# A fused four-layer graph kernel: the 512 wide activations made already turned, the degree scaling moved into K, and a new order of the work

## The chip, the cores and the metric

The kernel runs on the 8 cores of one Trainium2 chip. Each core gets 16 of the 128 graphs and all weights; no core talks to another. The time is that of the slowest core, in device microseconds, and the number that counts is the median of several runs.

## What is computed

Four graph layers in a row on `x` (128 graphs, 128 nodes, 256 features) with one adjacency `adj` per graph, each followed by a residual and a layer norm. Layer 1, the hypergraph convolution, is the one that the change rewrites:

```python
def hypergraph_conv(x, adj, W, b):
    H = (adj != 0).astype(x.dtype)
    w = adj.reshape(N, -1)[:, :C]
    xw = jnp.einsum('ncd,hd->nch', x, W)
    Dn = jnp.einsum('nce,ne->nc', H, w)
    Dn = jnp.where(Dn > 0, 1.0 / Dn, 0.0)
    Be = H.sum(axis=1)
    Be = jnp.where(Be > 0, 1.0 / Be, 0.0)
    m = Be[:, :, None] * jnp.einsum('nce,nch->neh', H, xw)
    out = Dn[:, :, None] * jnp.einsum('nce,neh->nch', H, m)
    return out + b
...
h = jax.nn.relu(hypergraph_conv(x, adj, W1, b1))    # 256 -> 512
h = layer_norm(h, gamma, beta)
y = hypergraph_conv(h, adj, W2, b2)                 # 512 -> 256
return y + x
...
x = _layernorm(x + L0(x, adj))   # three GCN layers
x = _layernorm(x + L1(x, adj))   # the above
x = _layernorm(x + L2(x, adj))   # attention-like row weights
x = _layernorm(x + L3(x, adj))   # three hops of a softmaxed adjacency
```

## The kernel before, in words

A core works on 8 pairs of graphs (`G = 2`, `PAIRS = 8`), nodes on the partitions. Every step of a pair (a few instructions on one engine) has a name, and five tables, `PE_PLAN`, `ACT_PLAN`, `DVE_PLAN`, `POOL_PLAN` and `SP_PLAN`, give each step a number for each of the 8 pairs. `in_order` sorts a table by these numbers, and each engine runs its steps in that order, whatever pair they belong to; only the order counts, the numbers are not used at run time. Engines hand over through semaphores (`after(eng, signal, pair)`). PE's results go to the 8 PSUM banks in turn (`take`): a step waits until the bank's use eight turns ago has been read (`read`). SP issues all DMAs in its own order.

Weights and activations of the dense products are split in a leading and a trailing part (`_hi`, `_lo`, type fp32r), and `mm3` makes three matmuls of each product. ACT makes the leading part by a copy (line 810), and DVE the trailing part by a subtraction (line 1030); for pairs 4 to 7 POOL makes two of them (`h1_lo`, `h2_lo`, lines 1310 and 1315). Transposes and the products with adjacency or K are plain fp32.

The steps of layer 1, per pair: `k` makes K (H·B·Hᵀ) and the degrees as a 129th column of `kdeg`; `deg_floor`, `deg_rec` and `degree` (DVE) make `deg_inv`. `kx` applies K to `x1`, turned (features on the partitions). `widen0` and `widen1`, one per graph, make the 512 wide rows: `kxT` is the stationary side, and `hyp_w1T` streams by 512 columns:

```python
def widen(g, p):
    bank = take(f"widen{g}", p)
    ...
    rows_by(bank[:, 0:DH], kxT[p], hyp_w1T, g).then_inc(widen_ps.sem, 1)
```

DVE's `h_pre` multiplies by `deg_inv` and adds the bias row (line 1099), ACT's `relu` follows in place (line 892), DVE's `stats_h` and `moments_lnh` measure the rows for the layer norm, PE's `turn_h0/1` transpose them (four 128x128 transposes a graph, line 700), ACT's `hT_hi` and DVE's `hT_lo` split them out of PSUM. `narrow0/1` multiply by the centred second weight `w2c`, `s0/1` (DVE, line 1118) scale by the norm's `rstd` that POOL's `root_h` makes, `mix0/1` (PE, line 715) apply K again, and `r1` (DVE) scales by `deg_inv` and adds the residual. The layer norm's shift is folded into `w2c`.

Later steps of a pair that are named below: `r2` (DVE, line 1164) adds the attention's result before norm 2; `x3T`, `x3T_lo`, `s_y2_0/1`, `y0`, `y1` are the products of layer 3; `hop1` (PE line 777, DVE line 1190) and `hop2` (PE line 783, DVE line 1203) its two hops; the last norm and the store end the pair. PE starts with 9 matmuls of the identity (`WARM_UP`, line 797) and has six steps `setup_fill0` to `5` of three such matmuls each (line 571); their results are not used. In the trace a plain fp32 matmul stands as two records, a transpose and an fp32r matmul as one.

Of the kernel before, what the change touches and what calls it, by code (L numbers as in the profile page):

```python
# [1426 lines left out]
```

## Time and profile before

| | |
|---|---|
| Time, median of 3 runs | 226.32 us (226.11 to 226.57) |
| The profiled execution | 225.47 us |
| Its span on the slowest core (core 3) | 223.7 us (all cores 222.6 to 223.7) |
| Granted TensorE clock, mean of a core | 0.994 to 1.000 |
| Busy: PE, DVE, ACT, POOL | 96%, 72%, 65%, 55% |
| Moved by DMA | 10.03 MB |

The span runs from the first to the last instruction on the core; the remaining 1.8 us of the profiled execution lie around it. The durations of single matmul records overlap, since matmuls are pipelined: what a matmul costs PE is the distance from its start to the next one's, not its duration. The chain of the page follows back, from the last instruction, what released each.

### The profile page before, as it was taken

To read this page: it belongs to the slowest core of one execution; us is meant where nothing else is said; L and a number is where in the kernel's file an instruction comes from. 1 tells how busy PE (TensorE), PEld (TensorE's weight loads), DVE (VectorE), ACT (ScalarE), POOL (GpSimd) and SP (SyncE) were. 2 spreads that over 40 slices of the span, in tenths; PEclk is the share of its full clock that TensorE was granted. 3 is DMA by queue.
4 is the path that set the end of the run, shared out by engine and by line. 5 is a ranking of instruction groups with operands and counts; after the bars stand their busy time and mean duration, and the time that the engine had idled before them with its cause. 6 is when DMAs were issued, how large, how long until landed. Compare 5 with 4: busy or idle time off the path is not lost.

```text
span 223.7 us, 5137 instructions; the slowest of 8 cores (222.6 to 223.7 us)
## 1 busy us (share of the span) xinstructions
PE 215.3 (96%) x1592; PEld 204.9 (92%) x1592; DVE 161.5 (72%) x513; ACT 145.2 (65%) x339; POOL 124.0 (55%) x227
## 2 busy tenths in 40 slices
PE   7899999999999999999999999999999999999990
PEld 7897999999999999999999999999999999998980
DVE  0444548479565769759899877967879788996894
ACT  3347678677498458565758656755668588786740
POOL 2113576994985979874544793560375616254433
PEclk9999999999999999999999999999999999999998
DMA  4979448010000000000000000000000010011112
GB/s 109 234 208 293 95 121 254 14 47 0 3 0 0 4 0 0 4 0 0 0 4 1 3 0 0 4 1 0 3 0 23 29 47 0 4 48 48 50 47 94
DMA packets 9022, 10.03 MB, mean 45 GB/s; under 512 B 930, under 2 KB 7588, under 8 KB 8996
## 3 DMA queue, kind: packets, MB, share of 16 engines
q1 hardware_dynamic: 8996, 9.71, 15.4%
q8 instruction: 13, 0.21, 0.4%
q14 instruction: 13, 0.11, 0.2%
HBM read 7.61 MB, written 2.10 MB: 43 GB/s over the span
## 4 chain that ended last, share of the span: by engine, by line
PE 83%; issue 5%; DVE 4%; DMA 3%; POOL 2%; SPq 1%; ACT 0%; POOLq 0%; DVEq 0%
PE bank L577 19%; PE bank L578 18%; PE bank L579 18%; PE bank L592 9%; PE bank L700 3%; PE bank L715 3%; DMA x_in<-in_x 3%; PE bank L585 3%; PE bank L783 2%; PE bank L681 2%; PE bank L777 2%; PE bank L733 1%; DVE x L1164 1%; PE bank L615 1%; PE bank L741 1%
## 5 line engine op out<-in xcount | busy, mean ns | idle before, releaser
L1320 POOL TENSOR_SCALAR ln_var_eps<-ln_mean_var 128x2 f32<-128x2 f32 x31 | 7.1, 230 | 42.4 <-DVE ln_mean_var L1022 41.8
L838 ACT ACTIVATE x<-x,ln_shift,ln_rstd 128x256 f32<-128x256 f32 x48 | 26.3, 598 | 6.6 <-POOL ln_shift L1328 6.5
L1323 POOL TENSOR_TENSOR ln_rstd<-ln_var_eps,neg_half 128x2 f32<-128x2 f32 x31 | 22.3, 719 | 2.6
L577 PE MATMUL bank<-w_hop_hi,x3T_hi 128*128 128x256 f32 x64 | 19.0, 296 | 0.4 <-DVE x3T_lo L1030 0.4
L577 PE MATMUL bank<-w2c_hi,hT_hi 128*128 128x256 f32 x64 | 18.9, 296 | 0.0
L579 PE MATMUL bank<-w_hop_hi,x3T_lo 128*128 128x256 f32 x64 | 18.0, 281 | 0.0
L1016 DVE BATCH_NORM_STATS2 ln_stats<-x 128x6 f32<-128x256 f32 x48 | 17.8, 413 | 0.2
L578 PE MATMUL bank<-w_hop_lo,x3T_hi 128*128 128x256 f32 x64 | 17.9, 280 | 0.0
L579 PE MATMUL bank<-w2c_hi,hT_lo 128*128 128x256 f32 x64 | 17.9, 279 | 0.0
L578 PE MATMUL bank<-w2c_lo,hT_hi 128*128 128x256 f32 x64 | 17.9, 279 | 0.0
L1099 DVE SCALAR_TENSOR_TENSOR h_act<-bank,deg_inv,hyp_b_row 128x512 f32<-128x512 f32 x16 | 11.9, 742 | 7.6 <-issue 5.9
L577 PE MATMUL bank<-hyp_w1T_hi,kxT_hi 128*128 128x512 f32 x32 | 13.5, 422 | 0.0
L810 ACT ACTIVATE hT_hi<-bank 128x512 fp32r<-128x512 f32 x16 | 9.5, 592 | 5.6 <-PE bank L700 5.4
L577 PEld LDWEIGHTS bank<-w_hop_hi,x3T_hi 128*128 128x128 f32 x64 | 12.1, 189 | 0.9 <-issue 0.8
L579 PE MATMUL bank<-hyp_w1T_hi,kxT_lo 128*128 128x512 f32 x32 | 12.6, 395 | 0.0
L578 PE MATMUL bank<-hyp_w1T_lo,kxT_hi 128*128 128x512 f32 x32 | 12.6, 395 | 0.0
L1118 DVE SCALAR_TENSOR_TENSOR h_w<-bank,lnh_rstd,hyp_shift 128x256 f32<-128x256 f32 x16 | 7.5, 477 | 6.5 <-PE bank L579 6.2
L1344 POOL TENSOR_TENSOR alphaT<-e_exp,adjT 128x256 f32<-128x256 f32 x8 | 6.4, 799 | 10.5 <-ACT e_exp L947 10.5
L578 PEld LDWEIGHTS bank<-w_hop_lo,x3T_hi 128*128 128x128 f32 x64 | 12.1, 189 | 0.1
L577 PEld LDWEIGHTS bank<-w2c_hi,hT_hi 128*128 128x128 f32 x64 | 12.1, 189 | 0.1
L578 PEld LDWEIGHTS bank<-w2c_lo,hT_hi 128*128 128x128 f32 x64 | 12.1, 189 | 0.1
L579 PEld LDWEIGHTS bank<-w2c_hi,hT_lo 128*128 128x128 f32 x64 | 12.0, 188 | 0.0
(180 smaller groups left out, 830.1 us busy)
## 6 DMA issues: line engine op xcount, KB each, us to landing
x_in<-in_x SPq DMA_DIRECT2D x8, 256.0 KB, 4.3
out<-y SPq DMA_DIRECT2D x7, 256.0 KB, 2.2
adjT<-in_adjT SPq DMA_DIRECT2D x8, 128.0 KB, 7.0
x<-in_w SPq DMA_DIRECT2D x3, 256.0 KB, 6.9
qkv<-in_w_hop SPq DMA_DIRECT2D x2, 384.0 KB, 6.1
y_pair<-in_hyp_w2T SPq DMA_DIRECT2D x1, 512.0 KB, 9.8
h_act<-in_hyp_w1T SPq DMA_DIRECT2D x1, 512.0 KB, 9.4
bk_rows<-in_dif_bk SPq DMA_DIRECT2D x1, 384.0 KB, 4.2
```

What stands on the lines that cost most here:

```text
L577: mm(dst, lhsT[0], rhs[0], start=start, stop=False)
L578: mm(dst, lhsT[0], rhs[1], start=False, stop=False)
L579: return mm(dst, lhsT[1], rhs[0], start=False, stop=stop)
L585: last = turn(dst[:, at:at + N], src[:, g, c * P:(c + 1) * P], ident[:])
L592: last = mm(dst[:, at:at + N], src[:, g, c * P:(c + 1) * P], mix[:, g, 0:N], start=True, stop=True)
L810: return nc.scalar.activation(dst, src, ACT.Copy)
L838: nc.scalar.activation(buf[p][:, g, :], buf[p][:, g, :], ACT.Identity, bias=shift[n][p][:, g:g + 1], scale=rstd[n][p][:, g:g + 1]).then_in ...
L1016: v.bn_stats(stats[n][p][:, g, :], src).then_inc(stated[n].sem, 1)
L1099: v.scalar_tensor_tensor(h_act[p][:, g, :], bank_of(f"widen{g}", p)[:, 0:DH], deg_inv[p][:, g:g + 1], hyp_b1_row[:], ALU.mult, ALU.add).th ...
L1118: v.scalar_tensor_tensor(h_w2[p][:, g, :], bank_of(f"narrow{g}", p)[:, 0:F], rstd["lnh"][p][:, g:g + 1], hyp_shift[:], ALU.mult, ALU.add). ...
L1320: gp.tensor_scalar(var_eps[n][p][:], mean_var[n][p][:, :, 1], EPS, None, ALU.add).then_inc(averaged[n].sem, 1)
L1323: gp.tensor_tensor(rstd[n][p][:], var_eps[n][p][:], neg_half[:], ALU.pow).then_inc(rooted[n].sem, 1)
```

## The change

1. `widen0/1` no longer stand for a graph each but for half of the 512 features: now the weight is the stationary side and `kxT` of both graphs streams (256 columns), so the result is already turned. `turn_h0/1`, `h_pre`, `stats_h` and `moments_lnh` go. `relu` (ACT) reads PSUM, with the bias as a column per 128 features; `hT_hi` and `hT_lo` read its result in SBUF.
2. The norm of these rows: ACT squares them (`sq0/1`), DVE adds the four feature blocks (`q_add`), PE turns the 128x128 sums (`turn_q`, two transposes), DVE reduces them (`q_red`). The mean comes from two columns of ones added to `w2c` (so `narrow` is 258 wide, and takes both halves of `hT`), read by `neg_m0/1` (DVE); POOL's `root_h` makes the variance from both and then `rstd`.
3. Degrees: PE spreads `deg_inv` into a row (`deg`, two transposes of a broadcast column), DVE multiplies K by it (`kscale`), so both uses of K have the degree in them. `kx` waits for `k_scaled`; `r1` is a plain sum.
4. `h1_lo` and `h2_lo` of pairs 4 to 7 go from POOL to DVE; `ax` and `h1` of pair 0 are made in halves, in two banks each; `hyp_b1` is loaded as a column of single elements; several semaphores are joined.
5. All five tables are new.

```diff
-            def widen(g, p):
-                bank = take(f"widen{g}", p)
+            def widen(half, p):
+
+                bank = take(f"widen{half}", p)
                 pe.wait_ge(*lo_made["hyp_w1T"])
                 after(pe, kx_lo, p)
-                rows_by(bank[:, 0:DH], kxT[p], hyp_w1T, g).then_inc(widen_ps.sem, 1)
-
-            def turn_h(g, p):
-                bank = take(f"turn_h{g}", p)
-                after(pe, relu_sb, p, g + 1)
-                for h in range(HC):
-                    last = turn(bank[:, h * N:(h + 1) * N], h_act[p][:, g, h * P:(h + 1) * P], ident[:])
-                last.then_inc(hT_ps.sem, 1)
+                for i in range(HC // 2):
+                    h = half * (HC // 2) + i
+                    for c in range(FC):
+                        last = mm3(bank[:, i * G * N:(i + 1) * G * N], part(hyp_w1T, ALL, c, slice(h * P, (h + 1) * P)),
+                                   part(kxT[p], ALL, c, ALL, ALL), start=(c == 0), stop=(c == FC - 1))
+                last.then_inc(widen_ps.sem, 1)
+
+            def turn_q(p):
+
+                bank = take("turn_q", p)
+                after(pe, squares_added, p)
+                for g in range(G):
+                    last = turn(bank[:, g * N:(g + 1) * N], h_act[p][:, 0, g * N:(g + 1) * N], ident[:])
+                last.then_inc(q_ps.sem, 1)
 
             def narrow(g, p):
                 bank = take(f"narrow{g}", p)
                 pe.wait_ge(*lo_made["w2c"])
-                after(pe, hT_lo, p, g + 1)
+                after(pe, hT_lo, p)
                 for h in range(HC):
-                    last = mm3(bank[:, 0:F], part(hT[p], ALL, g, h, ALL), part(w2c, ALL, h, ALL),
+                    last = mm3(bank[:, 0:F + 2], part(hT[p], ALL, h, g, ALL), part(w2c, ALL, h, ALL),
...
+            def degree_row(p):
+                bank = take("deg", p)
+                after(pe, deg_done, p)
+                for g in range(G):
+                    last = turn(bank[:, g * N:(g + 1) * N], deg_inv[p][:, g:g + 1].to_broadcast([P, P]), ident[:])
+                last.then_inc(deg_ps.sem, 1)
...
+            def relu(half, p):
+                act.wait_ge(*const_in["hyp_b1"])
+                after(act, widen_ps, p, half + 1)
+                after(act, q_ps, h_act.before(p))
+                for i in range(HC // 2):
+                    h = half * (HC // 2) + i
+                    last = nc.scalar.activation(h_act[p][:, h, :], bank_of(f"widen{half}", p)[:, i * G * N:(i + 1) * G * N],
+                                                ACT.Relu, bias=hyp_b1_col[:, h:h + 1])
+                last.then_inc(relu_sb.sem, 1)
...
+            def square(half, p):
+                after(act, hT_lo, p, half + 1)
+                rows = of_half(h_act[p], half)
+                nc.scalar.activation(rows, rows, ACT.Square).then_inc(squared.sem, 1)
...
+            def k_scale(p):
+                after(dve, deg_ps, p)
+                after(dve, k_sb, p)
+                scaled = kdeg[p][:, :, 0:N]
+                v.tensor_tensor(scaled, scaled, bank_of("deg", p)[:, 0:G * N].rearrange("p (g n) -> p g n", g=G),
+                                ALU.mult).then_inc(k_scaled.sem, 1)
...
+            def add_squares(p):
+                h2 = h_act[p]
+                after(dve, squared, p)
+                v.tensor_tensor(h2[:, 0:2, :], h2[:, 0:2, :], h2[:, 2:4, :], ALU.add).then_inc(squares_added.sem, 1)
+                after(dve, squares_added, p, 1)
+                v.tensor_tensor(h2[:, 0, :], h2[:, 0, :], h2[:, 1, :], ALU.add).then_inc(squares_added.sem, 1)
...
+            def root_h(p):
+
+                after(pool, q_mean_made, p)
+                after(pool, row_mean_made, p)
+                gp.tensor_tensor(mean_sq[p][:], row_mean[p][:], row_mean[p][:], ALU.mult).then_inc(averaged["lnh"].sem, 1)
...
-    "ax": (5.76, 8.51, 11.95, 20.06, 27.14, 36.17, 53.84, 65.03),
...
+    "ax": (9.38, 12.85, 13.72, 17.61, 35.12, 38.26, 48.30, 56.52),
```

What the tables do to the order is seen in the programs as built. On PE, the beginning of the program, before (`x_in` and `adjT` are the first inputs, `axT` their product, `ident` the identity of the fills):

```order
L797 MATMUL bank<-ident 128x128 x9
L571 MATMUL bank<-ident 128x128 x3
L592 MATMUL bank<-adjT,x_in 128x128 x4
L571 MATMUL bank<-ident 128x128 x6
L592 MATMUL bank<-adjT,x_in 128x128 x4
L577 MATMUL bank<-axT_hi,w_hi 128x256
```

and after:

```order
L841 MATMUL bank<-ident 128x128 x9
L584 MATMUL bank<-ident 128x128 x15
L711 MATMUL bank<-incT_w,incT 128x129 x2
L653 MATMUL bank<-adjT,x_in 128x128 x4
L584 MATMUL bank<-ident 128x128 x3
L590 MATMUL bank<-axT_hi,w_hi 128x256
```

All six fills now stand before the first product or right behind the first two (before, two of the six stood at PE's very end), `k` of pair 0 comes first, and `ax` of pair 1 has gone behind `h1` of pair 0.

On PE, what stands between `turn_q` of pair 0 and its `mix0`, after (`h_act` are the summed squares, `hT` and `w2c` the sides of `narrow`, `h_w` the result of `s0`; before, this block had `L700 MATMUL bank<-ident,h_act 128x128 x4` twice a pair and no `deg_inv` row):

```order
L737 MATMUL bank<-ident,h_act 128x128 x2
L590 MATMUL bank<-w2c_hi,hT_hi 128x258
L777 MATMUL bank<-ident,deg_inv 128x128 x2
L590 MATMUL bank<-kxT_hi,hyp_w1T_hi 128x256
L590 MATMUL bank<-s_hi,adjT_parts_hi 128x256
L590 MATMUL bank<-w_hi,h2T_hi 128x256
L752 MATMUL bank<-h_w,kdeg 128x256
```

Of each product only the first row is shown: `narrow1` of pair 0 has 12 matmuls, then come `deg` of pair 3, a half of `widen` of pair 1 (12), `gcn` (6) and `s3` (12) of later pairs, and then `mix0`.

On DVE, the stretch in which pair 6's `x3T_lo` and pair 7's `r2` stand, before:

```order
L1156 TENSOR_TENSOR prob<-prob_e,prob_inv 128x2
L1164 SCALAR_TENSOR_TENSOR x<-qkv,prob,x 128x256 x2
L1016 BN_STATS ln_stats<-x 128x6 x2
L1022 BN_AGGR ln_mean_var<-ln_stats 128x2 x2
L1030 TENSOR_TENSOR x3T_lo<-bank,x3T_hi 128x512
```

and after:

```order
L1314 SCALAR_TENSOR_TENSOR y<-y,x 128x256 x2
L1105 TENSOR_TENSOR x3T_lo<-bank,x3T_hi 128x512
L1269 SCALAR_TENSOR_TENSOR x<-qkv,prob,x 128x256 x2
L1302 TENSOR_TENSOR y<-bank,bk_sum 128x512
L1091 BN_STATS ln_stats<-x 128x6 x2
L1097 BN_AGGR ln_mean_var<-ln_stats 128x2 x2
```

`x3T_lo` of pair 6 has changed places with `r2` of pair 7. At PE's end the last rows before are `hop1` (line 777), the 12 matmuls of `y0`, `hop2` (line 783) and the two fills; after, `y0` of pair 7 stands ahead of that pair's `y1`, and PE's last rows are:

```order
L592 MATMUL bank<-w_hop_hi,x3T_lo 128x256
L821 MATMUL bank<-s_y,alphaT 128x257 x2
L827 MATMUL bank<-hop,alphaT 128x256 x2
L284 UNCONDITIONAL_BRANCH
```

Here nothing is left between the last two hops.

## Rows read from the trace of the kernel before

**Rows 1.** The page: the span, and busy time by engine.
```profile
span 223.7 us, 5137 instructions; the slowest of 8 cores (222.6 to 223.7 us)
...
PE 215.3 (96%) x1592; PEld 204.9 (92%) x1592; DVE 161.5 (72%) x513; ACT 145.2 (65%) x339; POOL 124.0 (55%) x227
```

**Rows 2.** PE's waits, the one in the middle: who for whom, us, times, longest.
```profile
PE bank L577 <- DVE x3T_lo L1030: 0.4, 1, 0.4
```

**Rows 3.** Timeline of PE, 512 wide: start, duration, engine, line, operation.
```profile
101.56 0.40 PE L577 MATMUL bank<-hyp_w1T_hi,kxT_hi 128*128 128x512 f32 x1
...
102.03 0.40 PE L579 MATMUL bank<-hyp_w1T_hi,kxT_lo 128*128 128x512 f32 x1
```

**Rows 4.** Timeline of PE, 258 and 256 wide: first and last of six and nine.
```profile
208.92 0.29 PE L577 MATMUL bank<-w_s_hop_hi,x3T_hi 128*128 128x258 f32 x1
...
209.53 0.28 PE L579 MATMUL bank<-w_s_hop_hi,x3T_lo 128*128 128x258 f32 x1
...
214.37 0.28 PE L577 MATMUL bank<-w_hop_hi,x3T_hi 128*128 128x256 f32 x1
...
215.31 0.28 PE L579 MATMUL bank<-w_hop_hi,x3T_lo 128*128 128x256 f32 x1
```

**Rows 5.** The chain that ended last: start, us, what; `turn_h`, `s_row`.
```profile
120.67 0.44 PE bank L700 x4
...
206.70 0.23 PE bank L760 x2
```

**Rows 6.** Timeline of PE, the first 10 us.
```profile
5.52 1.41 PE L571 MATMUL bank<-ident 128*128 128x128 f32 x6
6.76 1.06 PE L592 MATMUL bank<-adjT,x_in 128*128 128x128 f32 x8
7.66 1.50 PE L571 MATMUL bank<-ident 128*128 128x128 f32 x12
9.95 1.13 PE L592 MATMUL bank<-adjT,x_in 128*128 128x128 f32 x8 [0.79 <-DMA x_in<-in_x]
```

**Rows 7.** Groups by line and form: count, busy us, mean ns, idle before.
```profile
L1099 DVE SCALAR_TENSOR_TENSOR h_act<-bank,deg_inv,hyp_b_row 128x512 f32<-128x512 f32 x16 | 11.9, 742 | 7.6 <-issue 5.9 <-PE bank L579 1.6
L1016 DVE BATCH_NORM_STATS2 lnh_stats<-h_act 128x6 f32<-128x512 f32 x16 | 10.8, 678 | 1.1 <-ACT h_act L892 1.1
L1030 DVE TENSOR_TENSOR h1T_lo<-h1T_raw,h1T_hi 128x512 fp32r<-128x512 f32 x4 | 2.7, 684 | 0.1
L892 ACT ACTIVATE h_act<-h_act 128x512 f32<-128x512 f32 x16 | 10.1, 631 | 2.4 <-DVE h_act L1099 2.3
L810 ACT ACTIVATE hT_hi<-bank 128x512 fp32r<-128x512 f32 x16 | 9.5, 592 | 5.6 <-PE bank L700 5.4
L850 ACT ACTIVATE h1T_raw<-bank,vec_cols 128x256 f32<-128x256 f32 x16 | 6.7, 472 | 2.3 <-PE bank L579 2.3
L1310 POOL TENSOR_TENSOR h1T_lo<-h1T_raw,h1T_hi 128x512 fp32r<-128x512 f32 x4 | 5.2, 1291 | 1.1 <-ACT h1T_hi L810 1.1
L1323 POOL TENSOR_TENSOR lnh_rstd<-lnh_var_eps,neg_half 128x2 f32<-128x2 f32 x8 | 5.8, 722 | 0.7
```

**Rows 8.** Timeline of PE and DVE, the last 25 us.
```profile
199.06 1.40 DVE L1164 SCALAR_TENSOR_TENSOR x<-qkv,prob,x 128x256 f32<-128x256 f32 x2
...
213.05 1.13 PE L777 MATMUL bank<-s_y,alphaT 128*128 128x257 f32 x4
...
215.38 0.88 DVE L1190 SCALAR_TENSOR_TENSOR hop<-bank,sum_inv,y_pair 128x256 f32<-128x256 f32 x2
...
215.91 1.13 PE L783 MATMUL bank<-hop,alphaT 128*128 128x256 f32 x4 [0.32 <-DVE hop L1190]
...
216.17 0.68 DVE L1197 TENSOR_TENSOR y<-bank,bk_sum 128x512 f32<-128x512 f32 x1
...
216.88 0.48 DVE L1203 SCALAR_TENSOR_TENSOR y<-bank,sum_inv,y 128x256 f32<-128x256 f32 x1
```

**Rows 9.** DMA issues: KB each, median us from issue to landing.
```profile
x<-in_w SPq DMA_DIRECT2D x3, 256.0 KB, 6.9
```

More of the change, by code:

```diff
@@ L254, in after @@
 def after(eng, signal, pair, k=None):
-    if pair >= 0:
+    if pair >= signal.first:
         eng.wait_ge(signal.of(pair), signal.at(pair, k))
@@ L475, in graph_block_kernel @@
         setup_read = {"setup_w2_sums": (w2_rows_sb, 1), "setup_wa": (wa_sb, 2)}
-        takes = [use for use in in_order(PE_PLAN) for _ in range(2 if use[0] in ("hop1", "hop2") else 1)]
+        takes = [use for use in in_order(PE_PLAN) for _ in range(2 if use[0] in ("hop1", "hop2") or use in (("ax", 0), ("h1", 0)) else 1)]
         bank_turn = {}
@@ L650, in s2_ @@
                 pe.wait_ge(*lo_made["w2"])
-                after(pe, h1_lo, p)
-                weigh(bank, h1T[p], w2).then_inc(s2_ps.sem, 1)
+                first = p == 0
+                after(pe, h1_lo, p, 1 if first else 2)
+                for at in range(G * FC):
+                    g, c = at // FC, at % FC
+                    if first and at == 1:
+                        after(pe, h1_lo, p, 2)
+                    last = mm3(bank[:, g * F:(g + 1) * F], part(h1T[p], ALL, c, g, ALL), part(w2, ALL, c, ALL),
+                               start=(c == 0), stop=(c == FC - 1))
+                last.then_inc(s2_ps.sem, 1)
             def as2(p):
@@ L788, in _ @@
                 "ax": ax, "h1": h1, "s2": s2_, "as2": as2, "s3": s3_, "gcn": gcn, "k": k, "kx": kx,
-                "x2T": x2T_, "ak": ak, "score": score_row,
-                "x3T": x3T_, "s_row": s_row, "hop1": hop1_, "hop2": hop2_,
+                "x2T": x2T_, "ak": ak, "deg": degree_row, "score": score_row,
+                "x3T": x3T_, "turn_q": turn_q, "s_row": s_row, "hop1": hop1_, "hop2": hop2_,
                 "y1": lambda p: y_(1, y1_ps, p), "y0": lambda p: y_(0, y0_ps, p),
             }
-            per_graph = {"widen": widen, "turn_h": turn_h, "narrow": narrow, "mix": mix, "attend": attend, "s_y2_": s_y2_}
-            pe.wait_ge(ident_made, 1)
+            per_graph = {"widen": widen, "narrow": narrow, "mix": mix, "attend": attend, "s_y2_": s_y2_}
+            pe.wait_ge(consts_set, 2)
             for _ in range(WARM_UP):
@@ L961, in _ @@
             }
-            per_graph = {"relu": relu, "hT_hi": hT_hi_, "qkv": keep_qkv, "s_y2_": keep_s_y2}
+            per_graph = {"relu": relu, "sq": square, "hT_hi": hT_hi_, "qkv": keep_qkv, "s_y2_": keep_s_y2}
             for name, p in in_order(ACT_PLAN):
@@ L1050, in h1_lo_ @@
             def h1_lo_(p):
+                after(dve, s2_ps, h1T.before(p))
+                for c in range(FC) if p == 0 else ():
+                    after(dve, h1_hi, p, c + 1)
+                    v.tensor_tensor(h1T[p][1][:, c, :, :], h1T_raw[p][:, c, :, :], h1T[p][0][:, c, :, :].bitcast(F32),
+                                    ALU.subtract).then_inc(h1_lo.sem, 1)
+                if p == 0:
+                    return
                 after(dve, h1_hi, p)
-                after(dve, s2_ps, h1T.before(p))
                 trailing(flat(h1T[p][1]), flat(h1T_raw[p]), flat(h1T[p][0]), h1_lo)
@@ L1091, in kx_lo_ @@
                 trailing(flat(kxT[p][1]), bank_of("kx", p)[:], flat(kxT[p][0]), kx_lo)
-            def h_pre_(g, p):
-                dve.wait_ge(*const_in["hyp_b1"])
-                after(dve, widen_ps, p, g + 1)
-                after(dve, deg_done, p)
-                after(dve, hT_ps, h_act.before(p), g + 1)
-                after(dve, stated["lnh"], h_act.before(p), g + 1)
-                v.scalar_tensor_tensor(h_act[p][:, g, :], bank_of(f"widen{g}", p)[:, 0:DH], deg_inv[p][:, g:g + 1],
-                                       hyp_b1_row[:], ALU.mult, ALU.add).then_inc(h_pre.sem, 1)
@@ L1102, in stats_h, with hT_lo_ @@
-            def stats_h(g, p):
-                after(dve, relu_sb, p, g + 1)
-                measure("lnh", p, g, h_act[p][:, g, :])
-            def hT_lo_(g, p):
-                after(dve, hT_hi, p, g + 1)
-                after(dve, narrow_ps, hT.before(p), g + 1)
-                trailing(hT[p][1][:, g, :, :].rearrange("p h n -> p (h n)"), bank_of(f"turn_h{g}", p)[:],
-                         hT[p][0][:, g, :, :].rearrange("p h n -> p (h n)"), hT_lo)
+            def hT_lo_(half, p):
+                after(dve, hT_hi, p, half + 1)
+                after(dve, narrow_ps, hT.before(p))
+                part = slice(half * (HC // 2), (half + 1) * (HC // 2))
+                trailing(hT[p][1][:, part].rearrange("p h g n -> p (h g n)"), h_act[p][:, part].rearrange("p h n -> p (h n)"),
+                         hT[p][0][:, part].rearrange("p h g n -> p (h g n)"), hT_lo)
@@ L1112, in s_, with mean_off_ @@
+            def mean_off_(g, p):
+                after(dve, narrow_ps, p, g + 1)
+                after(dve, averaged["lnh"], row_mean.before(p), 1)
+                v.tensor_scalar(row_mean[p][:, g:g + 1], bank_of(f"narrow{g}", p)[:, F:F + 1], 1.0 / DH, None,
+                                ALU.mult).then_inc(row_mean_made.sem, 1)
             def s_(g, p):
```

436 lines of the change are left out of this document (256 added, 180 removed), and 149 rows, old and new, of tables (ACT_PLAN, DVE_PLAN, PE_PLAN, POOL_PLAN).

## The prediction

> **What bounds the kernel now.** Read the page first: PE is busy for 215.3 of 223.7 us, the others for 161.5 (DVE), 145.2 (ACT) and 124.0 us (POOL) [rows 1]. A busy PE could still be one that waits inside its matmuls, so read its waits next. After its first instruction it has three: 0.79 us for an input at the start [rows 6], 0.4 us for DVE's `x3T_lo` [rows 2] and 0.32 us for DVE's `hop1` [rows 8], both near the end. The 190 us between have none. So PE's own work sets the time: what the change does to PE's work counts in full, and what it does to the other engines counts only where it makes PE wait. The duration of a matmul record is no price, since records overlap; the prices below are distances between starts.
>
> **PE's work, part by part.** *The transposes of the activations go.* Four take 0.44 us [rows 5], so one takes 0.11 us; 16 such steps (2 a pair, 8 pairs) are 7.0 us less. *`turn_q` and `deg` come:* 2 transposes each, 32 in all. `turn_q` is a transpose like the others, and `deg` is made like `s_row` (line 760), of which two take 0.23 us [rows 5]; at 0.11 us each it is 3.5 us more.
>
> *`widen` is cut the other way:* before 12 matmuls of 512 columns a pair, after 24 of 256. From 101.56 to 102.03 us there are two steps of 0.235 us [rows 3]; from 214.37 to 215.31 us eight of 0.1175 us [rows 4]. 12 x 0.235 = 24 x 0.1175 = 2.82 us: nothing changes. Twice as many weight loads are needed, but the 256 wide rows already have one load each, and keep that pace. *`narrow` goes from 256 to 258 columns:* from 208.92 to 209.53 us there are five steps of 0.122 us [rows 4], against 0.1175; 192 matmuls x 0.0045 = 0.9 us. The rows are read to 0.01 us over six matmuls, so it may be less; two columns of 256 in proportion would be 0.0009 us each, 0.2 us in all. I take 0.7 us, nearer to the row. Sum of PE's work: -7.0 + 3.5 + 0 + 0.7 = -2.8 us.
>
> The Trainium skill prices these shapes too (TensorE: Matmul & The Clock Gate, "Wait — 56ns, not 53.3ns?"): at the full clock a matmul costs its columns at 2.4 GHz and a fixed 2.5 ns. By that rule the 96 added matmuls of `widen` cost 0.24 us and the columns of `narrow` 0.16 us, so PE's work would fall by 3.1 and not 2.8 us, and the forecast would be 223.6. The trace has 235 ns where the rule gives 216, so I go by the rows.
>
> **The start.** Before, PE's first product starts at 6.76 us; at 9.95 us it starts the second, after 12 filling records and a wait of 0.79 us for `x_in` [rows 6]. After, five fills come first, 30 records behind the same warm-up. The first six run from 5.52 to 6.76 us as before; the next 24 run at the pace of the row at 7.66 us, whose 12 records take (1.50 - 0.28) / 11 = 0.11 us each: 2.7 us, so `k` of pair 0 starts at 9.45 us. From there nearly all work lies ahead of PE, where before at 9.95 us one `ax` (0.89 us, from 6.76 to 7.66) was already done. The wait for pair 1's `x_in` is gone, as that product now starts after some 13 us. Net: 9.45 - 9.95 + 0.9 = +0.4 us.
>
> **The end.** `hop1` and `hop2` of pair 7 start at 213.05 and 215.91 us [rows 8]. Of these 2.86 us, `hop1` takes 0.87, `y0` 12 x 0.1175 = 1.41, and PE idles for the rest, 0.58 (the waits count 0.3 of it, as the modelled end is later). After, `y0` is earlier, and between the hops there is only DVE's chain: `hop1`'s end, three small instructions of some 0.2 us, and half of the 0.88 us of line 1190: 1.05 us, with hand-overs 1.25. (Bounds: 0.9 and 1.6 us, if DVE is held by one 0.68 us subtraction more.) PE idles 1.25 instead of 0.58: +0.7 us. But DVE then has no `y0` between `hop1` and `hop2`: before it ran from 216.17 to 216.85 and held line 1203 until 216.88 us, while the first `hop2` was there at about 216.45: -0.4 us.
>
> *`x3T_lo` of pair 6* waited in DVE's queue behind `r2` of pair 7, 1.40 us from 199.06 us, and its statistics [rows 8], and PE waited 0.4 us for it [rows 2]. It now stands ahead of `r2`: -0.4 us. What is late next is `r2` itself, one subtraction (0.68 us) later, and behind it norm 2 and `x3T` of pair 7. The work that PE has ahead of `x3T` covers most of that; bounds 0 and 0.5 us, I take +0.1, near none, because PE has three 1.41 us products there. So -0.3 us.
>
> **The other engines.** *ACT* per pair: before 2 x 0.631 (`relu`) + 2 x 0.592 (`hT_hi`) = 2.45 us. After, `relu` is four of 256 columns like line 850 (0.472), `hT_hi` reads SBUF and the square is like line 892 (0.631): 1.89 + 1.26 + 1.26 = 4.41 us. That is 15.7 us more, 161 us, 72% [rows 1, 7]. *DVE* loses 2 x (0.742 + 0.678) = 2.8 us a pair, and two aggregations; it gains `kscale`, `q_add` and `q_red`. For a sum of 256 columns I take 0.41, between half of 0.684 and the 0.48 of line 1203, so 0.41 + 0.68 + 0.41 + 0.41 and small ones that about make up for the aggregations: 1.9 us. Minus 7 us in all, plus 8 x 0.684 for `h1_lo` and `h2_lo`: some 160 us, unchanged. *POOL* loses 8 x 1.29 us and gains two small instructions in `root_h`. All this I cost at nothing, since PE covers it.
>
> *The new wait:* `s0`, and behind it `mix0`, now wait for `narrow1`, `neg_m1`, and four instructions of `root_h` (three of some 0.3 us apart and 0.72). With `s0` (0.48) and hand-overs this is 2.8 us. DVE's and POOL's queues stand behind it only if it is late. In the order shown PE has `deg`, a half of `widen`, `gcn` and `s3` between: 0.2 + 1.4 + 0.7 + 1.4 = 3.7 us. It is covered by 0.9 us.
>
> **Sum.** -2.8 + 0.4 + 0.7 - 0.4 - 0.3 = -2.4 us. The profiled execution took 225.47 us, 0.85 less than the median of 226.32; I put the difference on the median: **223.9 us**.
>
> **The rivals.** *Cheaper columns:* if the two added columns of `narrow` cost their proportion, 0.2 us instead of 0.7, the time is 223.4 us. This is also where the rule cited above points.
>
> *Weights first:* the first DMA is now `w1`. DVE's queue begins with its trailing part, and `incidence` of pair 0, and so `k`, which is PE's first work, stand behind it. With the median landing of such a load, 6.9 us [rows 9], from an issue at 0.7: 7.6 us, ACT 0.63, DVE 0.68, then `incidence`, the reciprocal and POOL's `inc_w`, some 1.4: 10.3 us, and not 9.45. PE starts 0.9 us later: 224.8 us. Against it: the load is first in an idle queue.
>
> *ACT becomes the bound:* with 16 us more, and all its queue in order, its slack goes from 78 to 62 us, but not evenly. If each pair costs PE 0.2 us, the time is 225.5 us. For it: `relu`, `hT_hi`, DVE's `hT_lo` and the squares form one chain ahead of `narrow`. Against it: the old chain was longer, since it had a transpose and `h_pre` on it. The Trainium skill speaks against the move itself (ScalarE: Activation LUTs, "Rules for kernel authors"): relu, multiplications and additions belong on VectorE; no run here shows that yet.
>
> *Slower, by `root_h`:* where POOL is in the middle of a pair's residual (`xx`, two instructions of 512 columns like line 1310, 1.29 each [rows 7]), the chain of 2.8 us grows to 5.4, and `mix0` comes 1.7 us late. At one pair the time is 225.6; from two pairs on the gain is lost: 223.9 + 2 x 1.7 = 227.3 us. For it: the cover is only 0.9 us. Against it: `xx` is needed only by `r1` and can stand elsewhere.
>
> **How the numbers follow.** The forecast 0.48; cheaper columns 0.15; weights first 0.12; ACT 0.15; `root_h` 0.10. A difference under 0.2% (0.45 us) can't be told from none here. The band of no change is 225.9 to 226.8: half of the ACT case, whose price may well be 0.25 to 0.35 us a pair, lies in it, 0.07; `root_h` at one pair adds 0.01 to it, the rest of that case is slower, 0.09. So faster 0.83, same 0.08, slower 0.09. The range reaches down to 222.9, where `narrow` costs 0.2 and neither the start nor `hop1` adds anything; up to 225.9 it holds the first three cases.
>
> **What would show it.** Right: no record of `h_act` transposes but two a pair; `widen` at distances of 0.1175 us; `k` starting at 9.4 to 9.5 us; no PE wait over 0.5 us between 15 and 195 us; the last `hop2` starting at 213.2 to 213.7 us after a PE wait of over 0.5 us. Wrong: PE waits for `hT_lo`, `h_w` or `kdeg` in the middle, a later `k`, or transposes of `deg_inv` over 0.15 us apart.

## The result, and the profile after

The changed kernel takes **224.55 us** (median of 4 runs, 224.44 to 224.65), the kernel before 226.44 us on the same chip (4 runs, 226.11 to 226.68): ratio 0.9924, 95% interval 0.9901 to 0.9947, so 1.9 us or 0.8% faster. The forecast was 223.9 us, the range 222.9 to 225.9. Executions in which some cores show a lower granted clock and take longer are left out of every median here.

The profiled execution after took 224.65 us. The page of its slowest core:

```profile
span 222.9 us, 5344 instructions; the slowest of 8 cores (221.5 to 222.9 us)
...
PE 213.4 (96%) x1656; PEld 207.6 (93%) x1656; DVE 170.0 (76%) x531; ACT 157.7 (71%) x374; POOL 127.8 (57%) x236
```

Beside [rows 1]: PE 1.9 us less, ACT 12.5 us more, DVE 8.5 us more where none was forecast. The two profiled executions differ by 0.82 us (225.47 and 224.65), the medians by 1.9: the one before lies 1.0 us under its median, and a likely reason is found below.

PE's waits after (who for whom, us in total, times, longest); beside the first instruction's own there are two:

```profile
PE bank L841 <- POOL neg_half L1362: 1.5, 1, 1.5
PE bank L827 <- DVE hop L1295: 1.0, 1, 1.0
PE bank L752 <- DVE h_w L1223: 0.4, 1, 0.4
```

The waits for `x_in` [rows 6] and `x3T_lo` [rows 2] are gone. The one for `hop1` grew, as forecast; the one for `h_w` (line 752, `mix0` of pair 0) is new and was forecast to be covered. PE's timeline at the start, on core 2 and then on core 5:

```profile
1.53 4.21 PE L841 MATMUL bank<-ident 128*128 128x128 f32 x18 [1.53 <-POOL neg_half L1362]
5.53 4.57 PE L584 MATMUL bank<-ident 128*128 128x128 f32 x30
9.94 0.61 PE L711 MATMUL bank<-incT_w,incT 128*128 128x129 f32 x4
...
5.18 3.51 PE L584 MATMUL bank<-ident 128*128 128x128 f32 x30
8.53 0.61 PE L711 MATMUL bank<-incT_w,incT 128*128 128x129 f32 x4
```

`k` (line 711) follows the fills without a wait on both, but the fills end 1.4 us apart. On core 5 the 30 fills take 3.35 us, 0.11 us each. On core 2 the 18 warm-up records ahead of them take 4.00 us, 0.22 us each, and the fills go on at that pace, 0.213 us from start to start, until 7.75 us; the last twenty run at 0.111. The next rows are of core 2 (columns: window; busy time and records, counted wherever they reach into the window, of PE, of its loads, of DVE, ACT, POOL; granted clock; DMA share; GB/s):

```profile
5.00:6.00 1.00, 1.00 (x7) 1.00 (x7) 0.62 (x6) 0.00 (x0) 0.20 (x1) 1.00 0.86 194
8.00:9.00 1.00, 1.00 (x11) 1.00 (x11) 0.55 (x5) 0.00 (x0) 0.34 (x1) 1.00 0.83 231
```

The clock column reads 1.00 in both, but the trace's record of the granted clock has no entry before 7.75 us on core 2 (4.79 on core 5): its first entry, the full level (2.4 GHz), begins there, and the column counts the time without an entry as full. On all eight cores this first entry begins where the distances halve, at 4.8 to 7.75 us; before it PE, busy since 1.5 us, runs at half the pace, as the lower level (1.2 GHz) would give. The spans follow, from 221.5 (core 5) to 222.9 us (core 2): from `k`'s start to the span's end each core takes 212.8 or 212.9 us.

The end of pair 7, on PE and DVE, to be held against [rows 8]:

```profile
213.18 1.03 PE L821 MATMUL bank<-s_y,alphaT 128*128 128x257 f32 x4
...
214.66 0.88 DVE L1295 SCALAR_TENSOR_TENSOR hop<-bank,sum_inv,y_pair 128x256 f32<-128x256 f32 x2
...
215.20 1.13 PE L827 MATMUL bank<-hop,alphaT 128*128 128x256 f32 x4 [0.99 <-DVE hop L1295]
216.00 0.48 DVE L1308 SCALAR_TENSOR_TENSOR y<-bank,sum_inv,y 128x256 f32<-128x256 f32 x1 [0.47 <-PE bank L827]
```

From `hop1` to `hop2` it is 2.02 us now (forecast: 0.87 + 1.25 = 2.12), and the first `hop2` starts 0.71 us earlier than before (215.91).

### The profile page after: what moved, and what is told of

The parts are those of the page before. It is cut to its first block, busy times and chain, and to the rows that moved or that the text cites. A ratio compares the mean times of both kernels' runs of the same rounds, so it can differ in the third digit from the quotient of the medians.

```text
span 222.9 us, 5344 instructions; the slowest of 8 cores (221.5 to 222.9 us)
## 1 busy us (share of the span) xinstructions
PE 213.4 (96%) x1656; PEld 207.6 (93%) x1656; DVE 170.0 (76%) x531; ACT 157.7 (71%) x374; POOL 127.8 (57%) x236
## 3 DMA queue, kind: packets, MB, share of 16 engines
q1 hardware_dynamic: 9380, 9.45, 15.0%
## 4 chain that ended last, share of the span: by engine, by line
PE 92%; POOL 3%; issue 2%; DVE 1%; ACT 0%; POOLq 0%
PE bank L590 20%; PE bank L592 20%; PE bank L591 20%; PE bank L605 6%; PE bank L752 3%; PE bank L653 3%; PE bank L598 3%; PE bank L821 3%; PE bank L827 3%; PE bank L584 2%; PE bank L841 2%; PE bank L711 2%; PE bank L770 1%; PE bank L628 1%; PE bank L804 1%
## 5 line engine op out<-in xcount | busy, mean ns | idle before, releaser
L956 ACT ACTIVATE h_act<-bank,hyp_b_col 128x256 f32<-128x256 f32 x32 | 13.4, 470 | 9.4 <-PE bank L592 5.8
L590 PE MATMUL bank<-w2c_hi,hT_hi 128*128 128x258 f32 x64 | 19.1, 298 | 0.0
L590 PE MATMUL bank<-kxT_hi,hyp_w1T_hi 128*128 128x256 f32 x64 | 18.6, 290 | 0.0
L591 PE MATMUL bank<-w2c_lo,hT_hi 128*128 128x258 f32 x64 | 18.2, 284 | 0.0
L592 PE MATMUL bank<-w2c_hi,hT_lo 128*128 128x258 f32 x64 | 18.1, 283 | 0.0
L591 PE MATMUL bank<-kxT_lo,hyp_w1T_hi 128*128 128x256 f32 x64 | 17.9, 279 | 0.0
L592 PE MATMUL bank<-kxT_hi,hyp_w1T_lo 128*128 128x256 f32 x64 | 17.9, 279 | 0.0
L1105 DVE TENSOR_TENSOR hT_lo<-h_act,hT_hi 128x512 fp32r<-128x512 f32 x16 | 13.3, 829 | 2.9 <-ACT hT_hi L854 2.8
L1416 POOL TENSOR_TENSOR incT_w<-incT,edge_inv 128x256 f32<-128x256 f32 x8 | 5.4, 672 | 14.9 <-DVE edge_inv L1159 14.7
L1403 POOL TENSOR_TENSOR adjT_parts_lo<-adjT,adjT_parts_hi 128x256 fp32r<-128x256 f32 x8 | 7.8, 977 | 8.2 <-ACT adjT_parts_hi L854 8.2
```

The costliest lines, as they stand in the source:

```text
L590: mm(dst, lhsT[0], rhs[0], start=start, stop=False)
L591: mm(dst, lhsT[0], rhs[1], start=False, stop=False)
L592: return mm(dst, lhsT[1], rhs[0], start=False, stop=stop)
L956: last = nc.scalar.activation(h_act[p][:, h, :], bank_of(f"widen{half}", p)[:, i * G * N:(i + 1) * G * N], ACT.Relu, bias=hyp_b1_col[:, h: ...
L1105: v.tensor_tensor(dst, src, hi.bitcast(F32), ALU.subtract).then_inc(done.sem, 1 if done.per == 1 or done is hT_lo else 2)
L1403: gp.tensor_tensor(flat(adjT_parts[p][1]), flat(adjTs[p]), flat(adjT_parts[p][0]).bitcast(F32), ALU.subtract).then_inc(adjT_lo.sem, 1)
```

## Where the predicted time went

The account of the two profiled executions, slowest cores. Work is the sum of the distances between PE's starts, by kind of matmul, with the waits taken out. A wait is here what its step takes beyond a usual one, 0.16 us more than the idle time that the profile gives:

| step | predicted | in the profile |
|---|---|---|
| `turn_h` out, `turn_q` and `deg` in | -3.5 | -3.4 |
| `widen` | 0 | +0.1 |
| `narrow` | +0.7 | +0.6 |
| all other matmuls | 0 | +0.5 |
| start: `k` 3.18 later than the first product before, less that one's 12 fills and `x_in` wait (2.29 together) | +0.4 | +0.9 |
| `x3T_lo` of pair 6 | -0.3 | -0.6 |
| `mix0` of pair 0 | 0 | +0.6 |
| `hop1` to `hop2` of pair 7 | +0.7 | +0.7 |
| DVE's end without `y0` | -0.4 | -0.1 |
| sum | -2.4 | -0.8 (225.47 to 224.65; the rounded rows give -0.7) |

The experiments test the lines on which the sum missed, and two that seemed right. All times are medians; the kernel after was run again later on another chip and took 224.51 us (6 runs), so 224.5 is what each variant of it stands beside. The kernel before is less steady: 225.61 to 227.13 us by chip.

## The experiments

**The start.** Four of the five leading fills out:

```diff
-    "setup_fill3": 5.76,
-    "setup_fill4": 7.00,
-    "setup_fill1": 7.64,
-    "setup_fill2": 8.29,
```

> The kernel after the change without four of its five leading fills (24 filling records of 0.11 us fewer before the first product). Theory, fills on the path: k of pair 0 has its inputs at about 6.6 us and starts there instead of at 9.1 to 9.9 us; the next works (k of pair 1, its inputs ready at 9.4 us, ax of pair 1, the high part of w2) may then be waited for, so of the 2.6 us of fills between 1.0 and 2.6 us come off: 222.0 to 223.5 us beside some 224.6. Rival, the start is bound by the loads and the small instructions: PE waits instead of filling, and the time stays within 0.4 us. Second rival, the clock: without the fills PE stands idle, the granted clock rises later than the 4.8 to 7.8 us seen now, and the time is 0.5 us or more longer.

222.98 us (6 runs, 222.78 to 223.19), 1.6 us less than the kernel after; ratio to before on the same chip 0.9812 (0.9777 to 0.9848). PE's timeline, core 2 and then core 5:

```profile
5.52 1.41 PE L580 MATMUL bank<-ident 128*128 128x128 f32 x6
6.93 0.68 PE L707 MATMUL bank<-incT_w,incT 128*128 128x129 f32 x4
7.95 1.13 PE L649 MATMUL bank<-adjT,x_in 128*128 128x128 f32 x8 [0.33 <-DMA x_in<-in_x]
...
6.71 0.68 PE L707 MATMUL bank<-incT_w,incT 128*128 128x129 f32 x4 [0.80 <-POOL incT_w L1406]
```

Now `k` waits for its input and starts at 6.45 to 7.14 us on the eight cores, where the fills had kept it until 8.53 to 9.94. The fills stood on the path. The slowest `k` starts 2.8 us earlier and the longest span of the trace is 2.4 us shorter, so later waits, as that of 0.33 us for `x_in`, took back some 0.4 us. The clock's record begins at 4.5 to 7.6 us, no later than with the fills. The same with only two out, `setup_fill1` and `setup_fill2`:

> The kernel after the change with two of its five leading fills left out (12 records of 0.11 us, 1.3 us). Theory, fills on the path: k of pair 0 starts 1.3 us earlier and the time falls by 1.0 to 1.3 us, to about 223.4. Rival, loads bound the start: less than 0.4 us. Rival, clock: unchanged rise, as PE is still busy from 4.7 to over 7.8 us.

223.68 us (6 runs, 223.10 to 224.04): 0.9 us less, a little under what was expected. In both, the longest span fell by more than the time: by 2.0 us with four out and by 1.5 with two (medians), and the time lies 1.8 to 2.9 us above the longest span, where it lies 1.7 to 1.8 above it in the kernel after. What makes up that difference stays open.

**PE as the bound.** Every transpose of `turn_q` and `deg` twice:

```diff
-                    last = turn(bank[:, g * N:(g + 1) * N], h_act[p][:, 0, g * N:(g + 1) * N], ident[:])
+                    for _ in range(2):
+                        last = turn(bank[:, g * N:(g + 1) * N], h_act[p][:, 0, g * N:(g + 1) * N], ident[:])
...
-                    last = turn(bank[:, g * N:(g + 1) * N], deg_inv[p][:, g:g + 1].to_broadcast([P, P]), ident[:])
+                    for _ in range(2):
+                        last = turn(bank[:, g * N:(g + 1) * N], deg_inv[p][:, g:g + 1].to_broadcast([P, P]), ident[:])
```

> The kernel after the change with every transpose of turn_q and of deg made twice (32 records more, same output). Theory, PE's work sets the time in full: 32 x 0.11 us = 3.5 us more, 228.1 us, ratio 1.0156 to the kernel after, and about 1.008 to the kernel before. Rival, another engine (ACT with 15.7 us more work, or DVE) has become a part of the bound: PE's added work falls into its waits, and the time grows by less than 2.5 us.

227.49 us (12 runs, 227.20 to 227.59): 2.95 us more. In its trace the 32 transposes cost 0.109 us each, 3.5 us together; 0.56 us of it went into `mix0`'s wait, which this trace doesn't have. So added PE work counts in full but for the wait that it fills, and no other engine has become the bound.

**`mix0` of pair 0.** DVE and POOL of the kernel after on the way to it (`narrow1`'s last matmul starts at 66.39, `mix0` at 70.83 us):

```profile
66.11 1.62 POOL L1452 TENSOR_TENSOR x<-x 128x512 f32<-128x512 f32 x1
...
67.23 0.53 DVE L1208 TENSOR_SCALAR q_mean<-q_mean 128x2 f32<-128x2 f32 x1
67.67 0.68 DVE L1105 TENSOR_TENSOR h1T_lo<-h1T_raw,h1T_hi 128x512 fp32r<-128x512 f32 x1
67.83 0.56 POOL L1435 TENSOR_TENSOR mean_sq<-row_mean 128x2 f32<-128x2 f32 x1
68.27 0.68 DVE L1105 TENSOR_TENSOR hT_lo<-h_act,hT_hi 128x512 fp32r<-128x512 f32 x1
68.48 0.53 POOL L1437 TENSOR_TENSOR q_var<-q_mean,mean_sq 128x2 f32<-128x2 f32 x1
```

Three instructions of two columns take 0.53 to 0.56 us, where their usual time is 0.17 to 0.20: `q_mean` ends with POOL's residual of pair 2 (67.73 us), and POOL's `mean_sq` and `q_var` end with DVE's two subtractions. That is 1.05 us on the chain. Here the residual stands behind `root_h`:

```diff
-    "xx": (44.05, 49.49, 61.30, 91.09, 117.93, 130.38, 144.06, 159.60),
+    "xx": (44.05, 49.49, 65.20, 91.09, 117.93, 130.38, 144.06, 159.60),
```

> The kernel after the change with one step of POOL moved: the residual of pair 2 (xx) behind root_h of pair 0 instead of ahead of it. Theory: PE's wait of 0.4 us for h_w of pair 0 goes, and the time falls by 0.3 to 0.5 us, as PE's work is the bound everywhere behind it. Rival: the wait is covered by something later that is late as well (r1 or a later pair waits for xx), and the time stays within 0.2 us.

224.54 us (6 runs): no gain. `q_mean` takes 0.17 us, POOL's two still 0.60 and 0.53. The wait is gone from the list and `mix0` starts at 70.44 instead of 70.83. On this core `k` started 0.09 us earlier, so 0.30 us of that is the edit's. But `widen` of pair 1, which followed without a gap at 77.65, starts at 77.53, so 0.27 us was back by then. POOL and DVE behind it, first of this kernel, then of the kernel after:

```profile
72.86 1.28 POOL L1384 TENSOR_TENSOR w_hop_lo<-qkv,w_hop_hi 128x512 fp32r<-128x512 f32 x1
...
73.19 1.50 DVE L1197 TENSOR_TENSOR h_act<-h_act 128x512 f32<-128x512 f32 x1 [0.38 <-ACT h_act L972]
...
76.71 0.67 DVE L1105 TENSOR_TENSOR kxT_lo<-bank,kxT_hi 128x512 fp32r<-128x512 f32 x1
...
73.58 0.75 DVE L1197 TENSOR_TENSOR h_act<-h_act 128x512 f32<-128x512 f32 x1 [0.35 <-ACT h_act L972]
...
76.45 0.67 DVE L1105 TENSOR_TENSOR kxT_lo<-bank,kxT_hi 128x512 fp32r<-128x512 f32 x1
```

The moved residual put POOL's `w_hop_lo` under DVE's sum of squares (line 1197), which took 1.50 us instead of 0.75, and `kxT_lo`, for which `widen` waits, came 0.26 us later.

**`h1_lo` and `h2_lo`.** The prediction costed their move to DVE at nothing. Undone for pairs 4 to 7:

```diff
 DVE_PLAN
-    "h1_lo": (13.30, 19.71, 23.02, 29.70, 43.23, 50.30, 64.92, 78.48),
+    "h1_lo": (13.30, 19.71, 23.02, 29.70, None, None, None, None),
-    "h2_lo": (21.19, 26.67, 35.21, 39.17, 53.56, 62.55, 88.40, 101.42),
+    "h2_lo": (21.19, 26.67, 35.21, 39.17, None, None, None, None),
 POOL_PLAN
+    "h1_lo": (None, None, None, None, 43.22, 50.30, 64.92, 78.48),
+    "h2_lo": (None, None, None, None, 53.56, 62.55, 88.40, 101.42),
```

> The kernel after the change with the trailing parts of h1 and h2 of pairs 4 to 7 put back from DVE to POOL, as before. DVE loses 8 subtractions (some 170 - 7 = 163 us busy), POOL gains 8 of about 1.3 us (138 us). Theory, neither engine bounds: the time stays within 0.3 us. Rival, the move was worth something: the chain from h1 or h2 to the next product is 0.6 us longer on POOL, and at places where PE has no other work the time grows by 0.5 us or more.

228.38 us (4 runs, 228.30 to 228.46): 3.9 us more, slower than the kernel before on its chip (1.0119, 1.0102 to 1.0136). PE's waits, and POOL's queue ahead of the largest:

```profile
PE bank L754 <- DVE h_w L1225: 1.7, 1, 1.7
...
PE bank L592 <- POOL h1T_lo L1424: 1.3, 1, 1.3
...
PE bank L592 <- POOL h2T_lo L1429: 0.7, 1, 0.7
...
69.17 1.80 POOL L1429 TENSOR_TENSOR h2T_lo<-h2T_raw,h2T_hi 128x512 fp32r<-128x512 f32 x1
70.92 1.29 POOL L1424 TENSOR_TENSOR h1T_lo<-h1T_raw,h1T_hi 128x512 fp32r<-128x512 f32 x1
72.17 0.20 POOL L1447 TENSOR_TENSOR mean_sq<-row_mean 128x2 f32<-128x2 f32 x1
```

Three waits, 3.7 us, where the kernel after has one of 0.4. The largest is the `root_h` rival at its forecast price: `root_h` of pair 0 behind two more long subtractions makes `mix0` 1.7 us late. With the new order, this move was worth more than the whole change gained; other places for the eight steps in POOL's queue were not tried.

**`narrow`'s two columns.** Left out; `neg_m` then reads the last weight column, so the mean in the normalisation is another:

```diff
-                    last = mm3(bank[:, 0:F + 2], part(hT[p], ALL, h, g, ALL), part(w2c, ALL, h, ALL),
+                    last = mm3(bank[:, 0:F], part(hT[p], ALL, h, g, ALL), part(w2c, ALL, h, slice(0, F)),
```

> The kernel after the change with narrow 256 columns wide instead of 258 (the two columns of the mean are left out, and neg_m reads the last weight column instead, so the output is another). Theory by the distances between starts (0.122 and 0.1175 us): 192 matmuls x 0.003 to 0.0045 us = 0.6 to 0.9 us less. Rival, columns in proportion (0.0009 us for two): 0.2 us less.

224.42 us (5 runs, 224.32 to 224.51): 0.1 us less, the price in proportion. `narrow`'s work fell by 0.09 us of the 0.61 that it had gained. Two rows inside a pair's two `narrow` steps, which run without a break, of this kernel, of the kernel after, of the kernel before:

```profile
167.73 0.28 PE L590 MATMUL bank<-w2c_hi,hT_hi 128*128 128x256 f32 x1
...
169.43 0.28 PE L592 MATMUL bank<-w2c_hi,hT_lo 128*128 128x256 f32 x1
...
167.78 0.28 PE L591 MATMUL bank<-w2c_lo,hT_hi 128*128 128x258 f32 x1
...
169.72 0.29 PE L592 MATMUL bank<-w2c_hi,hT_lo 128*128 128x258 f32 x1
...
168.63 0.28 PE L578 MATMUL bank<-w2c_lo,hT_hi 128*128 128x256 f32 x1
...
171.19 0.28 PE L579 MATMUL bank<-w2c_hi,hT_lo 128*128 128x256 f32 x1
```

14 steps in 1.70 us (0.121), 16 in 1.94 (0.121), 22 in 2.56 (0.116). Over all such distances of a trace the means are 120.6, 121.0 and 116.9 ns. So a `narrow` of 256 columns after is as slow as one of 258: not its width costs, but something else that the change brought.

**`widen` alone.** The kernel before with each product cut in two:

```diff
-                rows_by(bank[:, 0:DH], kxT[p], hyp_w1T, g).then_inc(widen_ps.sem, 1)
+                for half in range(2):
+                    cols = slice(half * F, (half + 1) * F)
+                    for c in range(FC):
+                        last = mm3(bank[:, cols], part(kxT[p], ALL, c, g, ALL), part(hyp_w1T, ALL, c, cols),
+                                   start=(c == 0), stop=(c == FC - 1))
+                last.then_inc(widen_ps.sem, 1)
```

> The kernel before the change with widen cut into 24 matmuls of 256 columns a pair instead of 12 of 512 (same output). By the prediction's rows (0.235 against 2 x 0.1175 us) nothing changes. By the distances in the two traces, where the widen steps took 23.31 us after and 22.85 us before: +0.5 us. Rival by the rule of the Trainium skill that was weighed (TensorE: Matmul & The Clock Gate, a fixed 2.5 ns a matmul): +0.24 us.

225.77 against 225.62 us, ratio 0.9998 (0.9984 to 1.0011): nothing that the times can tell. The +0.5 expected from the two traces came from a miscount: first steps of `widen` in the trace before, up to 0.42 us long, had been taken for partly waits. With them counted as work `widen` took 23.25 us before, 23.31 after and 23.33 here: 0.1 us, nearer to the prediction's 0 than to the 0.24 us of the rule that it had cited, which the times alone would not exclude. (Here `kxT` stays the stationary side; the kernel after has the weight there.)

**Where tiles lie.** Two kernels change the allocation: after with wider weight tiles, and before with a `w2c` of 258 columns of which it uses 256 (there the copy and the subtraction that fill it go by rows instead of flat, which the cut leaves out).

```diff
 after
-        w2c = halves("w2c", [P, HC, F + 2])
+        w2c = tuple(t[:, :, 0:F + 2] for t in halves("w2c", [P, HC, F + 32]))
-        w_s_hop2 = halves("w_s_hop2", [P, FC, 2 + F])
+        w_s_hop2 = tuple(t[:, :, 0:2 + F] for t in halves("w_s_hop2", [P, FC, F + 32]))
 before
-        w2c = halves("w2c", [P, HC, F])
+        w2c = tuple(t[:, :, 0:F] for t in halves("w2c", [P, HC, F + 2]))
```

> The kernel after the change with the weight tiles w2c and w_s_hop2 allocated 288 columns wide (1152 bytes a row) instead of 258 (1032 bytes), and used 258 wide as before: same instructions, only addresses differ. In the last experiments a step of narrow inside its runs took 0.121 us in the kernel after at 258 and 0.1206 at 256 columns, but 0.117 in the kernel before, so the two columns are not what it pays for. Theory, addresses: rows that start at multiples of 1032 bytes, and tiles behind them shifted by them, are read slower; here narrow falls to 0.117 us a step, and the time by 0.6 to 1.2 us. Rival, the order of the stationary operand (hT by part and then graph) or what stands beside it: the steps stay at 0.121 us and the time within 0.2 us.

> The kernel before the change with the tile w2c allocated 258 columns wide and used 256 wide: same instructions, only addresses differ. Theory, addresses: a step of narrow grows from 0.117 to 0.121 us, 192 x 0.004 = 0.8 us, and the tiles behind it may add some; the time grows by 0.6 to 1.2 us. Rival: no change, within 0.3 us.

> The kernel after the change once more, unchanged, so that the others of this call have it on the same chip: 224.4 to 224.7 us.

On one chip: the kernel after again 224.51 us (224.26 to 224.61), with the wider tiles 224.09 (223.68 to 224.19); the kernel before 226.41, with the 258 wide tile 226.91, ratio 1.0027 (1.0009 to 1.0045). Both move as the theory says, by less than it says, and not where it says. With the wider tiles `narrow` stays at 120.1 ns a step, but `widen` falls from 117.8 to 115.6 and `y0` and `y1` (line 590 with `w_hop`) from some 118.5 to 116.6: 0.35 and 0.33 us, of which 0.3 went into a longer wait of `mix0` (0.71 us). In the kernel before `narrow` grows from 116.9 to 118.5 ns and `h1` from some 117 to 120, 0.26 and 0.21 us, and `widen` doesn't change. These are no scatter: the kernel after and its repeat, on two chips, have 23.31 and 23.30 us for `widen`, 24.13 and 24.09 for `narrow`. From `k`'s start to the span's end, which leaves the first microseconds out, the eight cores of the repeat take 212.8 to 213.0 us, with the wider tiles 212.2 to 212.4. So the place of the tiles moves the pace of these matmuls by 1 to 3 ns each and some 0.4 us in all; part of `narrow`'s +0.6 and of the others' +0.5 is of this kind. Which place is a good one, and the rest of `narrow`'s 4 ns, stays open.

The second trace shows one thing more, the start of the kernel before in another execution:

```profile
PE bank L592 <- DMA x_in<-in_x: 1.8, 1, 1.8
```

1.8 us for `x_in` of pair 1, where [rows 6] have 0.79: the second product starts at 10.77 instead of 9.95 us, and this execution took 226.75 us. The kernel before starts as its loads land, and its span moves with them: in its first trace `k` starts at 11.87 to 13.00 us on the eight cores, and from there each takes 210.7 to 211.1 us. The kernel after is past its fills when that load is needed, and its two medians agree within 0.04 us. This would explain why the medians differ by 1.1 us more than the two profiled executions; no trace of an execution near the median of before shows it.

**The end.** `y0` of pair 7 back between the hops:

```diff
 PE_PLAN
-    "y0": (126.93, 148.64, 158.76, 179.53, 185.86, 194.09, 199.61, 205.68),
+    "y0": (126.93, 148.64, 158.76, 179.53, 185.86, 194.09, 199.61, 208.60),
 DVE_PLAN
-    "y0": (130.23, 151.00, 163.19, 182.09, 189.82, 195.98, 201.22, 208.25),
+    "y0": (130.23, 151.00, 163.19, 182.09, 189.82, 195.98, 201.22, 210.90),
```

> The kernel after the change with y0 of pair 7 put back between hop1 and hop2 on PE, and on DVE between hop1 and hop2 as well, as before. Theory by the prediction's terms: PE's idle time between the hops shrinks from 1.15 to about 0.58 us, and DVE's last chain is held by y0 for up to 0.4 us: the time falls by 0.2 to 0.5 us. Rival: DVE's y0 stands in the way of the first hop2 for as much as PE gains, and nothing changes.

224.33 us (5 runs, 224.12 to 224.44): 0.2 us less. PE and DVE:

```profile
212.37 1.13 PE L821 MATMUL bank<-s_y,alphaT 128*128 128x257 f32 x4 [0.55 <-POOL alphaT L1458]
...
214.76 1.03 PE L827 MATMUL bank<-hop,alphaT 128*128 128x256 f32 x4
214.96 0.69 DVE L1302 TENSOR_TENSOR y<-bank,bk_sum 128x512 f32<-128x512 f32 x1
215.69 0.48 DVE L1308 SCALAR_TENSOR_TENSOR y<-bank,sum_inv,y 128x256 f32<-128x256 f32 x1
```

`hop2` starts 0.44 us earlier and without a wait, but a part of that is spent ahead, where `hop1` now waits 0.55 us for `alphaT`. DVE's chain gains 0.31 us (215.69 against 216.00).

**The three that gained, together:** four fills out, `y0` between the hops, wider tiles.

> The kernel after the change with three edits together: four of the five leading fills left out (alone: 222.98 us), y0 of pair 7 between the hops (alone: 224.33), w2c and w_s_hop2 allocated 288 wide (alone: 224.09, beside 224.51 for the kernel after). Theory, PE's time is the bound and the gains add: 224.5 - 1.5 - 0.2 - 0.4 = 222.4 us. Rival, they share the same slack (what PE gains at the start or in its pace it waits for elsewhere): 223.0 us, as with the fills alone.

222.23 us (5 runs, 222.01 to 222.44), ratio to before on the same chip 0.9847 (0.9833 to 0.9862): the gains add, and the kernel is 2.3 us faster than the one after.

## Why the prediction was right in direction and 0.65 us low

**Right, and tested:** PE is the bound (2.95 us for 32 transposes more); the transposes cost 0.11 us; `widen` costs next to nothing (0.1 us); `hop1` to `hop2`; the `x3T_lo` wait goes and nothing late follows it. ACT came to 157.7 us where 161 were forecast, and PE never waits for it. The Trainium skill (ScalarE: Activation LUTs, "Rules for kernel authors") gives relu, additions and multiplications to VectorE; here 12.5 us more of work on ACT cost PE no wait. The weights-first rival fell too: it had `k` at 10.3 us, and without four of the fills `k` starts at 6.45 to 7.14 us.

**The start was mis-sized**, +0.9 in the profile for +0.4. The step that failed is "the next 24 run at the pace of the row at 7.66 us": that pace was read behind the change of pace at 6.7 us on that core, and other cores change later, up to 7.75 us. As no other work stands ahead of `k`, each fill at the slow pace is paid, and `k` of the slowest core started at 9.94 us, not at 9.45.

**That the number came so near is in part luck.** The working goes from one profiled execution to another, 225.47 - 2.4 = 223.1 us, and the profiled one took 224.65: 1.6 us more. The 0.85 us between profile and median, which the forecast carried over from before, did not come: after, the median lies 0.1 us under the profiled execution. So 0.65 us is left. The sign for the end missed too: the last `hop2` starts at 215.20 us, not at 213.2 to 213.7, since the start, `mix0` and the slower matmuls all stand ahead of it.

**`mix0` "is covered by 0.9 us"** is wrong at pair 0, where it cost 0.6 us. The cover was 0.9 us, and the chain grew by 1.05 us through DVE and POOL holding each other up, with some hand-overs more. The rival had the right place and another mechanism: POOL had ended the residual when `q_mean` was ready, so its queue cost nothing here; in the run with `h1_lo` and `h2_lo` on POOL the queue did cost it, 1.7 us.

**"Unchanged" for DVE, some 160 us,** was 170. The group rows of after (count, busy us, mean ns), two that grew and one that did not:

```profile
L1105 DVE TENSOR_TENSOR hT_lo<-h_act,hT_hi 128x512 fp32r<-128x512 f32 x16 | 13.3, 829 | 2.9 <-ACT hT_hi L854 2.8
...
L1105 DVE TENSOR_TENSOR h2T_lo<-h2T_raw,h2T_hi 128x512 fp32r<-128x512 f32 x8 | 8.2, 1024 | 1.9 <-ACT h2T_hi L854 1.8
...
L1105 DVE TENSOR_TENSOR kxT_lo<-bank,kxT_hi 128x512 fp32r<-128x512 f32 x8 | 5.5, 685 | 1.1 <-ACT kxT_hi L854 1.0
```

The same subtraction takes 685 ns with one input from PSUM, and up to 1.64 us with both in SBUF; [rows 7] had 684 for the latter. The change gave DVE 24 more of that kind. The first two rows hold 5.1 us more than they would at 679 to 685 ns each, half of the 10 us that were missed; most of the rest is in the two additions of `q_add` (790 and 586 ns for 0.68 and 0.41), `q_mean` (354 ns in the mean, 170 in most) and `deg_floor` (272 for 180).

**`narrow`** was near its size for a wrong reason: the 0.7 us was put on two columns, which cost 0.1. The "cheaper columns" rival had the price right and its sum wrong.

**The tail's -0.4** was -0.1: DVE was held before by `y0` until 216.88, after it waits for `hop2` until 216.00, which starts 0.71 us earlier than before. The step that failed is that the first `hop2` "was there at about 216.45", 0.54 us behind its start: after, with DVE free, line 1308 starts 0.80 us behind it, where before it was 0.97.

## What to carry to other kernels

Fill instructions in front of the first real work are paid for once that work's inputs are there before they end: compare the input's landing with the last fill on the slowest core, not on one. When a step is costed at nothing because "something covers it", count what stands in the queue of every engine on its chain. And before moving elementwise work between two engines, ask whether its inputs lie in SBUF or PSUM.
